# Max pooling over a graph: run ends from counts, 20 pools instead of 21, list steps from the fourth chunk

### What does this kernel compute?

```python
def _pool_max(h, edge_src, edge_dst):
    pooled = jax.ops.segment_max(h[edge_src], edge_dst, num_segments=N)
    cnt = jax.ops.segment_sum(jnp.ones((edge_dst.shape[0],), h.dtype), edge_dst, num_segments=N)
    return jnp.where((cnt > 0)[:, None], pooled, jnp.zeros((), h.dtype))
...
h1 = jax.nn.relu(embeddings @ Wp1.T + bp1)
p1 = _pool_max(h1, edge_src, edge_dst)
x = jax.nn.relu(jnp.concatenate([embeddings, p1], axis=1) @ Wm1.T + bm1)
p2 = _pool_max(x, edge_src, edge_dst)
y2 = jax.nn.relu(jnp.concatenate([x, p2], axis=1) @ Wm2.T + bm2)
x = _layernorm(y2 + x, ln2_g, ln2_b)
p3 = _pool_max(x, edge_src, edge_dst)
...
```

### What does the change do?

- Five pools of two tiles instead of four, so 20 pools and 160 chunks a layer. The key by which two edges are seen to share destination and pool is exact in 16 bits (destination x 20 + pool).
- An edge left in a pool's place carries, above its 9-bit pick, how many list entries stand before it. VectorE unpacks picks and counts, takes the minimum of the counts over the pools for each destination, and the running minimum from the next destination on; the run's end is the entry before that. One transpose carries it over partitions. A plain store and a load replace the 136 scatters of ends.
- `STEADY` (chunks over which the list's steps are spread) is 120 of 160 chunks, was 108 of 168. `LAG` in the first layer is 4 chunks, was 45.

```diff
-PAIRS = 4
+PAIRS = 5
...
+PICK_BITS = 9
+NOTHING = float((1 << 24) - 1)
...
-        STEADY = 108
-        LAG = (45, 0, 0)
+        STEADY = 3 * NCHUNK // 4
+        LAG = (4, 0, 0)
...
             # GpSimd, take_list
-            pool.dma_start(idx_f[:, :], IL[0:CELLS, :].rearrange("(p c) o -> p (c o)", p=P)).then_inc(idx_in, 16)
+            pool.dma_start(idx_f[:, :, :], IL[0:CELLS, :].rearrange("(g p c) o -> p g (c o)", g=NPOOL, p=P)).then_inc(idx_in, 16)
...
-                for t in range(T):
-                    pool.indirect_dma_start(out=ENDT, out_offset=bass.IndirectOffsetOnAxis(ap=end_idx[:, t:t + 1], axis=0),
-                                            in_=list_pos[:, t:t + 1], in_offset=None).then_inc(ends_left, 16)
-                pool.wait_ge(ends_left, 16 * T)
+                pool.wait_ge(ends_made, 1)
+                pool.dma_start(ENDT.rearrange("(p c) o -> p (c o)", p=P), ends[:, 1, :]).then_inc(ends_left, 16)
+                pool.wait_ge(ends_left, 16)
...
             # VectorE, edges: the value left carries a count
+            v.tensor_scalar(eq[:, :], rests[:, :], float(1 << PICK_BITS), float((1 - LIST0) << PICK_BITS), ALU.mult, ALU.add)
...
+            link(v.tensor_tensor(il_val[:, :], il_val[:, :], eq[:, :], ALU.add))
...
             # VectorE, take_list
-                v.tensor_copy(idx_b[:, :], idx_f[:, :]).then_inc(idx_ready, 1)
+                link(v.tensor_copy(idx_i[:, :, :], idx_f[:, :, :]))
+                picks = idx_f[:, :, :].bitcast(I32)
+                link(v.tensor_scalar(picks, idx_i[:, :, :], (1 << PICK_BITS) - 1, None, ALU.bitwise_and))
+                v.tensor_copy(idx_b[:, :, :], picks).then_inc(idx_ready, 1)
+                link(v.tensor_scalar(idx_i[:, :, :], idx_i[:, :, :], PICK_BITS, None, ALU.logical_shift_right))
+                link(v.tensor_copy(idx_f[:, :, :], idx_i[:, :, :]))
+                v.memset(from_on[:, :, NT:], NOTHING)
+                link(v.tensor_reduce(first_of[:, :], idx_f[:, :, :].rearrange("p g c -> p c g"), AX.X, ALU.min))
+                link(v.tensor_tensor(from_on[:, 0, 0:NT], first_of[:, :], from_on[:, 0, NT:], ALU.min))
+                by, at = 1, 0
+                while by < NT:
+                    link(v.tensor_tensor(from_on[:, 1 - at, 0:NT], from_on[:, at, 0:NT], from_on[:, at, by:by + NT], ALU.min))
+                    by, at = 2 * by, 1 - at
...
-                v.tensor_tensor(listF[:, 0:T], own, list_dst[:, 2:T + 2], ALU.not_equal)
...
-                link(v.tensor_tensor(last_of[:, :], own, list_junk[:, :], ALU.subtract))
-                link(v.tensor_tensor(last_of[:, :], last_of[:, :], listF[:, 0:T], ALU.mult))
-                v.tensor_tensor(end_idx[:, :], last_of[:, :], list_junk[:, :], ALU.add).then_inc(list_ready, 1)
...
             # VectorE, before the batch norm
-            v.tensor_copy(whole_row[:, :], bank[0][:, 0:P]).then_inc(whole_ready, 1)
+            v.tensor_copy(whole_row[:, :], bank[0][:, 0:P])
+            link(v.tensor_tensor(before[:, :], before[:, :], ident[:, :], ALU.add))
+            v.scalar_tensor_tensor(out=fix_old[:, 0:P], in0=before[:, :], scalar=NOTHING, in1=bank[0][:, P:2 * P],
+                                   op0=ALU.mult, op1=ALU.max).then_inc(whole_ready, 1)
+            v.wait_ge(whole_ready, 1)
+            link(v.tensor_reduce(later_on[:, 0:1], fix_old[:, 0:P], AX.X, ALU.min))
+            link(v.tensor_tensor(later_on[:, 1:2], later_on[:, 0:1], col[:, 6:7], ALU.min))
+            link(v.tensor_scalar(ends[:, 0, :], from_on[:, 1, 1:NT + 1], later_on[:, 1:2], None, ALU.min))
+            v.tensor_tensor(ends[:, 1, :], ends[:, 0, :], first_of[:, :], ALU.is_gt)
+            link(v.tensor_scalar(ends[:, 0, :], ends[:, 0, :], -1.0 - NONE_ROW, None, ALU.add))
+            link(v.tensor_tensor(ends[:, 1, :], ends[:, 1, :], ends[:, 0, :], ALU.mult))
+            v.tensor_scalar(ends[:, 1, :], ends[:, 1, :], float(NONE_ROW), None, ALU.add).then_inc(ends_made, 1)
...
             # TensorE, before the second product
+            pe.transpose(bank[0][:, P:2 * P], from_on[:, 1, 0:1].to_broadcast([P, P]), ident[:, :]).then_inc(whole_T, 1)
```

More of the change, by code:

```diff
@@ L49 @@
 CELLS = NPOOL * NP
+PICK_BITS = 9
+NOTHING = float((1 << 24) - 1)
+NO_DST = NP + 1
+assert (NO_DST + 1) * NPOOL < 1 << 16
 LIST0 = CELLS + 1
@@ L64 @@
 PAD_KEY = float(NP << DBITS)
-ENDS = NP + 2 + CAP
 WIDTH = 392
@@ L85, in build @@
     O = nc.dram_tensor("picks", (NP, CHUNKS * CHUNK), BF16, kind="Internal").ap()
-    ENDT = nc.dram_tensor("list_ends", (ENDS, 1), F32, kind="Internal").ap()
+    ENDT = nc.dram_tensor("list_ends", (NP, 1), F32, kind="Internal").ap()
     SLOW = [nc.dram_tensor(f"slow_max_{l}", (NP, D), F32, kind="Internal").ap() for l in range(LAYERS3)]
@@ L177, in build @@
         seg, last_of = sb("seg", [P, T]), in_parts("last_of", [P, T])
[L178 to L181, removed]
+        end_f = sb("end_f", [P, NT])
+        idx_f, idx_b = in_parts("idx_f", [P, NPOOL, NT]), in_parts("idx_b", [P, NPOOL, NT], BF16)
+        idx_i = in_parts("idx_i", [P, NPOOL, NT], I32)
+        first_of, from_on = in_parts("first_of", [P, NT]), in_parts("from_on", [P, 2, 2 * NT])
+        later_on, ends = sb("later_on", [P, 2]), sb("ends", [P, 2, NT])
         carry_mask = sb("carry_mask", [P, 1])
@@ L305, in build @@
         absent_in, absent_ready = sem("absent_in"), sem("absent_ready")
-        ends_left, ends_in, ends_ready = sem("ends_left"), sem("ends_in"), sem("ends_ready")
+        ends_made, ends_left, ends_in, ends_ready = (sem(n) for n in ("ends_made", "ends_left", "ends_in", "ends_ready"))
         whole_T, whole_ready = sem("whole_T"), sem("whole_ready")
@@ L427, in build, with slot_of @@
         TURNED = {turn_at(t): t for t in range(NT)}
-        assert NCHUNK % C_SLOTS == 0
+        def slot_of(n):
+            return n % NCHUNK % C_SLOTS
         POOL_OF = {t: g for g, ts in enumerate(POOLS) for t in ts}
@@ L479, in _ @@
                 sp.dma_start(IL[cell:cell + 1, :], guards[0:1, g:g + 1]).then_inc(il_zeroed, 16)
-            sp.dma_start(ENDT[0:NP, :].rearrange("(p c) o -> p (c o)", p=P), none[:, :]).then_inc(il_zeroed, 16)
             for l in range(LAYERS3):
@@ L494, in _ @@
             sp.wait_ge(zero_row_in, 16 * LAYERS3)
-            sp.wait_ge(il_zeroed, 16 * 5)
+            sp.wait_ge(il_zeroed, 16 * 4)
             sp.wait_ge(need_ready, 2)
@@ L590, in _ @@
             pool.memset(RT[:, :, :], -BIG)
-            pool.memset(empty[:, :], 512.0)
+            pool.memset(empty[:, :], NOTHING)
             pool.memset(pad_keys[:, :], PAD_KEY)
             pool.memset(guards[:, 0:1], -float(1 << DBITS))
-            pool.memset(guards[:, 1:2], PAD_KEY + (1 << DBITS))
-            pool.memset(none[:, :], -1.0).then_inc(fills_ready, 1)
+            pool.memset(guards[:, 1:2], PAD_KEY + (1 << DBITS)).then_inc(fills_ready, 1)
             pool.memset(row0[:, :], 0.0).then_inc(pool_const, 1)
@@ L611, in _ @@
             pool.iota(mark_i[:, :], pattern=[[0, 1]], base=127 + P // 2 - 1, channel_multiplier=-1)
-            pool.iota(end_idx[:, :], pattern=[[1, T]], base=0, channel_multiplier=T)
             pool.iota(listI[:, 0:1], pattern=[[0, 1]], base=0, channel_multiplier=-1)
@@ L680, in leave_edges @@
             def leave_edges():
-                pool.wait_ge(il_zeroed, 16 * 5)
+                pool.wait_ge(il_zeroed, 16 * 4)
                 pool.wait_ge(left_ready, 1)
@@ L690, in take_list @@
                 pool.wait_ge(left_ready, 1)
-                pool.wait_ge(il_zeroed, 16 * 5)
+                pool.wait_ge(il_zeroed, 16 * 4)
                 pool.dma_start(listF[:, :], bass.AP(tensor=IL.tensor, offset=IL.offset + CELLS, ap=[[T, P], [1, T + 2]])
                                ).then_inc(list_in, 16)
-                pool.dma_start(idx_f[:, :], IL[0:CELLS, :].rearrange("(p c) o -> p (c o)", p=P)).then_inc(idx_in, 16)
+                pool.dma_start(idx_f[:, :, :], IL[0:CELLS, :].rearrange("(g p c) o -> p g (c o)", g=NPOOL, p=P)).then_inc(idx_in, 16)
                 pool.wait_ge(idx_ready, 1)
-                pool.dma_start(IDX.rearrange("g n -> (g n)").rearrange("(p c) -> p c", p=P), idx_b[:, :]).then_inc(idx_stored, 16)
+                pool.dma_start(IDX.rearrange("g (p c) -> p g c", p=P), idx_b[:, :, :]).then_inc(idx_stored, 16)
                 pool.wait_ge(list_ready, 1)
-                for t in range(T):
-                    pool.indirect_dma_start(out=ENDT, out_offset=bass.IndirectOffsetOnAxis(ap=end_idx[:, t:t + 1], axis=0),
-                                            in_=list_pos[:, t:t + 1], in_offset=None).then_inc(ends_left, 16)
-                pool.wait_ge(ends_left, 16 * T)
-                pool.dma_start(end_f[:, :], ENDT[0:NP, :].rearrange("(t p) o -> p (t o)", p=P),
+                pool.wait_ge(ends_made, 1)
+                pool.dma_start(ENDT.rearrange("(p c) o -> p (c o)", p=P), ends[:, 1, :]).then_inc(ends_left, 16)
+                pool.wait_ge(ends_left, 16)
```

(41 more changed lines are left out.)

### What does the profiler show before the change?

One profiled execution on the slowest core, in us unless ns is written; L12 is line 12 of the kernel. 1 busy time (PEld: TensorE's weight loads), 2 busy tenths in 40 slices (PEclk: granted clock), 3 DMA queues, 4 the chain that ended last, 5 costly groups with the idle time before them and its releaser, 6 DMA issues. The chain is left out here.

```text
span 2420.7 us, 35018 instructions
## 1 busy us (share of the span) xinstructions
PE 2080.6 (86%) x12071; PEld 1551.1 (64%) x12071; DVE 1509.3 (62%) x2844; ACT 579.2 (24%) x1195; POOL 1460.1 (60%) x1439
## 2 busy tenths in 40 slices
PE   1988899899799998989967997778987989999994
PEld 1877688788789997888845553337653565543343
DVE  8998811114644547433353579992699975689775
ACT  0001100000454434555444322212110022010015
POOL 1777777776777777777077727755567134467121
PEclk9968999999899998999978999999999999999997
DMA  8771034425455554555412448984677424567302
GB/s 332 279 246 37 2 127 146 136 84 156 125 155 137 137 136 116 154 140 137 118 53 75 144 183 296 328 279 140 224 251 268 154 92 149 200 212 256 103 29 69
DMA packets 168074, 387.53 MB, mean 160 GB/s; under 512 B 50269, under 2 KB 74951, under 8 KB 164716
## 3 DMA queue, kind: packets, MB, share of 16 engines
q1 hardware_dynamic: 114764, 320.30, 39.8%
q0 software_dynamic: 53152, 65.14, 9.9%
HBM read 256.02 MB, written 129.29 MB: 159 GB/s over the span
## 5 line engine op out<-in xcount | busy, mean ns | idle before, releaser
L1897 PE MATMUL bank<-o_ring,h_parts 128*128 128x392 bf16 x3600 | 668.6, 333 | 73.6 <-DVE XA L1231 44.0
L1897 PEld LDWEIGHTS bank<-o_ring,h_parts 128*128 128x128 bf16 x3600 | 330.2, 98 | 387.7 <-issue 97.3
L710 POOL DMA_INDIRECT rings<-pool_in,list_src x408 | 404.6, 992 | 281.1 <-DVE rings L1243 164.3
L1231 DVE TENSOR_TENSOR XA<-bank,XA 128x784 f32<-128x784 f32 x480 | 462.2, 970 | 118.7 <-PE bank L1897 118.1
L685 POOL DMA_INDIRECT places_and_list<-il_val,il_idx x392 | 453.8, 1158 | 134.9 <-issue 128.6
L626 POOL DMA_INDIRECT adjacency<-total,place_i x392 | 375.7, 958 | 147.2 <-issue 117.4
L1021 DVE TENSOR_TENSOR lo_ring<-a_ring,hi_ring 128x640 fp32r<-128x640 f32 x250 | 204.1, 825 | 268.7 <-ACT x_hi_ring L1445 264.5
L1756 PE MATMUL bank<-hi_ring,x_hi_ring 128*128 128x320 f32 x1000 | 236.2, 318 | 20.6 <-DVE lo_ring L1021 14.2
L1439 ACT ACTIVATE hi_ring<-a_ring 128x640 fp32r<-128x640 f32 x250 | 184.4, 737 | 226.8 <-DMA a_ring<-adjacency 199.9
L1758 PE MATMUL bank<-lo_ring,x_hi_ring 128*128 128x320 f32 x1000 | 233.4, 316 | 0.0
L1760 PE MATMUL bank<-hi_ring,x_lo 128*128 128x320 f32 x1000 | 232.9, 315 | 0.0
(11 more groups left out here) (276 smaller groups left out, 2634.2 us busy)
## 6 DMA issues: line engine op xcount, KB each, us to landing
a_ring<-adjacency SPq DMA_DIRECT2D x315, 320.0 KB
running_max<-rings SPq DMA_DIRECT2D x102, 512.0 KB, 3.5
adjacency<-AT SPq DMA_DIRECT2D x25, 1600.0 KB, 13.6
o_ring<-picks SPq DMA_DIRECT2D x50, 784.0 KB, 6.0
o_ring<-places SPq DMA_DIRECT2D x25, 784.0 KB, 6.4
picks<-o_ring SPq DMA_DIRECT2D x25, 784.0 KB, 5.2
a_ring_b<-adjacency SPq DMA_DIRECT2D x60, 320.0 KB, 4.5
rings<-pool_in,list_src POOLq DMA_INDIRECT x408, 4.2
```

The costliest lines, as they stand in the source:

```text
L710: pool.indirect_dma_start(out=g_ring[:, u, :], out_offset=None, in_=H[l], in_offset=bass.IndirectOffsetOnAxis(ap=list_src[:, t:t + 1], axis=0)
L1231: v.tensor_tensor(run, got, run, ALU.max).then_inc(chunk_free, 1)
L1897: last = pe.matmul(out[o], h_parts[:, m % H_SLOTS, part, f * P:(f + 1) * P], o_ring[:, m % O_SLOTS, cols[o]], start=l < 2 and part == 0 an ...
```

### How fast was the old version?

| quantity | value |
|---|---|
| median time | 2421.47 us |
| profiled execution, time / span | 2422.2 us / 2420.7 us |
| TensorE matmul busy | 2080.6 us (86%) |
| VectorE busy | 1509.3 us (62%) |
| GpSimd busy | 1460.1 us (60%) |
| ends' scatter, line 699, GpSimd, x136 | 133.5 us busy |
| list gathers, line 710, GpSimd, x408 | 404.6 us busy |
| max of a chunk, line 1231, VectorE, x480 | 462.2 us busy |
| pick matmuls, line 1897, TensorE, x3600 | 668.6 us busy |
| granted TensorE clock, mean | 0.946 of full speed |

### Faster or slower?

New time over old: 0.9919, so faster.

The changed kernel took 2402.85 us (median of five, 2396.26 to 2405.47), the kernel before 2421.47 us beside it; the ratio is 0.9919, 95% interval 0.9897 to 0.9941. It is about 19 us faster, by 0.8%. The profiled executions have spans of 2420.7 us before and 2395.2 us after.

A forecast was written before the change was run, and what follows sets the result against it. VectorE was taken to bound the first pooling layer's stretch with list steps, TensorE the third layer. The terms summed as -19 - 4 - 2 + 5 = -20 us, giving 2401 us, range 2387 to 2412.

The forecast's parts named there:

- list steps absorbed in VectorE's idle time: First pooling layer: about 41 of 136 list steps, 19.6 us, move into the pools of two tiles; 11 us absorbed in idle time.
- fewer maxima: First pooling layer: eight chunks fewer take 7.8 us off VectorE, of which 4 us was counted.
- a wait that goes: End of the first pooling layer: the list ends well before the last chunk, so the 4.42 us wait for its first end tile goes.
- 2 us in the second: Second pooling layer: a gain of about 2 us.
- 4 us in the third: Third pooling layer, bound by TensorE: 16 of 336 matmuls with the absent row go, 4 us.
- added passes: Before the batch norm on VectorE: new unpacking, minima and counts, less four list operations, add about 5 us on the path.
- strongest counter-case: Pools of two tiles: VectorE waits in order for delayed gathers, TensorE runs out of slots; 2430 us; slower given 0.06.

### Why was the prediction right, and which terms were not?

**The outcome and its cause.** Forecast were 2401 us and a gain of 20 us: 19 us in the first pooling layer (11 us of list steps absorbed in VectorE's idle time, 4 us for fewer maxima, 4.4 us for a wait that goes), 2 us in the second and 4 us in the third, less 5 us for added passes. Measured were 2402.85 us and 19 us. That the sum held is in good part luck, as its errors nearly cancel. By the traces the first layer gained 9.1 us (306.9 to 300.0 us for chunks and ends, 37.8 to 35.6 us for its 25 end tiles), 10 us less than forecast; the chunks of the second and third gained 4.7 and 6.8 us, 5.5 us more; and 3.3 us were lost before the batch norm, 1.7 us less. These add up to 17.3 us; what is missing to 19 us is less than the spread between runs.

The main cause is two things together. One is the longer spread of the list's steps: with the steps over 103 instead of 120 chunks and all else as in the changed kernel, the three layers' chunks grew by 6.9, 2.2 and 1.6 us, and the kernel took 2414.19 us. The other is the pools: with four of two tiles again, layers 2 and 3 grew by 2.4 and 5.3 us, layer 1 by nothing, and the kernel took 2411.78 us. Together that is 6.9, 4.6 and 6.9 us, where the change had gained 6.9, 4.7 and 6.8 us. (Shares of about 2 us are no firmer than that: two kernels with the same pools and spread differ by 1.7 us in layer 2.) The counts that replace the scatter gain nothing by themselves: that part of the change alone took 2426.85 us, ratio 1.0033 to the kernel before. They permit an earlier start of the list, and going from chunk 29 to chunk 4 is worth 6.6 us in the traces (304.0 to 300.0 us, and 38.2 to 35.6 us for the end tiles).

**Right: the wait for the ends.** The prediction took 4.4 us for the first end tile. From the last max of layer 1 to its first end tile on TensorE it was 4.6 us before and is 0.3 us now. Beyond that the 25 tiles went 2.2 us faster, as five of them are there beforehand; with the list begun at chunk 29 they took 38.2 us again.

**Wrong: that the pools of two tiles absorb list steps.** The prediction moved 41 steps out of the saturated stretch and counted 11 us of them as absorbed in VectorE's idle time, and 4 us for the fewer maxima: 15 us. From first pick matmul to last max, layer 1 gained 2.6 us (302.3 to 299.7 us). Undoing the fifth pair left the layer at 299.8 us, so the 4 us for fewer maxima were not there; and with the list begun at chunk 29 the same stretch took 296.0 us, so 28 steps in the pools of two tiles cost 3.7 us more than at the end of the list. The step that failed is that idle time was taken as free. It stands at one place: VectorE comes to the picks of the next pool behind chunk 1 and there waits for a chain that starts only when the matmuls of the pool before are done. In it SyncE loads a row of places for each of the two tiles, ScalarE shifts it to the tile's own numbers (the move), and VectorE turns it into the 0/1 matrix (the pick); then come the second tile's move and pick. Here is that chain in the changed kernel, from the timeline of SyncE, ScalarE, VectorE and TensorE:

```profile
1350.09 8.12 PE L1925 MATMUL bank<-o_ring,h_parts 128*128 128x392 bf16 x48
...
1351.45 0.32 SPq L581 DMA_DIRECT2D running_max<-rings  x1
1351.88 1.08 SPq L552 DMA_DIRECT2D o_ring<-places  x2
...
1358.88 2.91 ACT L1578 ACTIVATE o_ring<-o_ring,neg_own 128x3136 bf16<-128x3136 bf16 x1 [17.58 <-DMA o_ring<-places]
1358.91 2.15 PE L1925 MATMUL bank<-o_ring,h_parts 128*128 128x392 bf16 x12
...
1361.83 0.98 DVE L1285 TENSOR_SCALAR o_ring<-o_ring 128x3136 bf16<-128x3136 bf16 x1 [6.58 <-ACT o_ring L1578]
...
1363.49 2.89 ACT L1578 ACTIVATE o_ring<-o_ring,neg_other 128x3136 bf16<-128x3136 bf16 x1
...
1366.42 0.98 DVE L1285 TENSOR_SCALAR o_ring<-o_ring 128x3136 bf16<-128x3136 bf16 x1 [3.28 <-ACT o_ring L1578]
...
1368.04 0.96 DVE L1260 TENSOR_TENSOR XA<-bank,XA 128x784 f32<-128x784 f32 x1
...
1369.06 4.10 PE L1925 MATMUL bank<-o_ring,h_parts 128*128 128x392 bf16 x12 [8.00 <-DVE XA L1260]
...
1373.20 0.97 DVE L1260 TENSOR_TENSOR XA<-bank,XA 128x784 f32<-128x784 f32 x1 [0.30 <-PE bank L1925]
```

The load is issued at 1351.88 us, the move starts 7.0 us later, and both picks are done at 1367.4 us. Meanwhile TensorE fills its three slots and then stands 8.00 us. What VectorE has to do for the waiting chunks afterwards, list steps included, is then paid in full before the next load can start: about nine steps in a pool, 0.4 us each from start to start, are 3.6 us, and the pool went from 21.1 us to 25.2 and 24.4 us. Two other things in these lines are not the reason. In this first pool the load also stood behind a store of the list in SyncE's order, 2.9 us after the matmuls had ended (1349.0 us); in the next two, which end the two lengths just given, it followed them by 0.1 to 0.2 us. And the 12 matmuls after the wait ran at a lower clock (4.10 us, against 2.15 us for the 12 before it), but VectorE waited only 0.30 us for them. What the waits leave of TensorE shows in the windows 1340 to 1400 us of the kernels before and after, and of a run that differs from the changed kernel in one thing, that VectorE makes these picks behind chunks 3 and 5 instead of both behind chunk 1:

```profile
1340.00:1400.00 60.00, 55.19 (x313) 32.90 (x312) 37.36 (x52) 18.82 (x17) 42.92 (x41) 1.00 0.48 169
```
```profile
1340.00:1400.00 60.00, 46.61 (x246) 26.99 (x244) 39.49 (x65) 14.72 (x13) 20.44 (x19) 0.91 0.51 182
```
```profile
1340.00:1400.00 60.00, 56.37 (x326) 34.48 (x324) 48.52 (x78) 18.90 (x17) 25.73 (x23) 1.00 0.69 245
```

TensorE issued 313 matmuls in 60 us before and 246 after; with the same list steps but the waits moved it issued 326, and VectorE did 48.52 us of work instead of 39.49 us. That run took 2383.13 us with 282.8 us in layer 1, so the place of the wait, and not the transfers or VectorE's work, is what kept the steps from being absorbed. The lines above show what VectorE's order costs: during its 6.58 us before the pick, a chunk already multiplied lay in PSUM (the third 12 of the 48 matmuls from 1350.09 us), and its max came at 1368.04 us, after both picks. The Trainium skill says in "TensorE: Matmul & The Clock Gate", section "Architectural detail", that ScalarE and VectorE are "strict FIFO", while TensorE's queue can pull weight loads ahead of matmuls; for VectorE the trace agrees, by that max at 1368.04 us.

The prediction's strongest counter-case named this chain of events (waits in program order, finished chunks held, TensorE out of slots) but with waits for gathers delayed by traffic, and at 2430 us. VectorE waited for no gather between 1325 and 1440 us of the changed kernel. Its waits are for the picks, 29.4 us in all there; they are there without any list step too, and the steps add 3 to 4 us to each of the pools.

**Too small: layers 2 and 3.** Forecast were 2 and 4 us, measured 4.7 and 6.8 us. The 16 matmuls with the absent row gave what was counted: 84.4 us for 336 became 80.4 us for 320, 4.0 us, and undoing the fifth pair cost layer 3 5.3 us. What was not counted is the spread: over 103 chunks, layer 2 takes 2.2 us and layer 3 1.6 us more. Why it matters there is not shown. In layer 2 of the kernel before, VectorE was busy 48.60 of 50 us with list steps (from 1850 us) and still 47.78 of 50 us behind the list (from 1900 us), so it is not plainly idle time behind the list that thinner steps use; and layer 3 is TensorE's throughout.

**Right in the work, not on the path: the added passes.** Forecast 5 us on the path, measured 3.3 us. VectorE's work there did grow by about 5 us, but before the change VectorE had stood 2.14 us for TensorE's transpose in front of the batch norm, and now it stands 0.32 us: 1.8 us of the new work fill a wait that the prediction had not counted. Five passes over 500 columns take 0.41 to 0.42 us each as estimated; one minimum over the pools takes 1.10 us, more than twice a pass over the same 500 columns. The Trainium skill calls the reduction, in "VectorE: DVE Perf Modes", section "Rules for kernel authors", the slowest VectorE operation; the trace agrees for this one, which reads 20 columns lying 25 apart for each result, but a reduction over 136 adjacent columns took 0.29 us beside 0.30 us for an operation on two inputs of 136.

**What stays open.** The 4.6 us by which the graph layers ended earlier in the profiled run was not pinned down; in five other runs with that code (two of them with the old key) the same point came at 1197.4 to 1205.2 us, so it is taken as spread between executions. How much of layer 1's gain is the spread and how much the start is not separable: the longer spread with the list begun at chunk 29 gave 2.9 us (304.0 against 306.9 us), the start at chunk 4 with 103 chunks gave 0.0 us (306.9 us), and both together 6.9 us. Nor was it run how much the scatter itself allows: in the kernel before, its first gather came at 1387.87 us, 56 us after the first pick matmul, and in the run with the list begun at chunk 29 the first step came 81 us after that point. So the new pools and spread, with a start near chunk 29, may well have been possible without the counts, which then cost 3.3 us for the 6.6 us of the earlier start.

### What carries over to other kernels?

Idle time of an engine is room for other work only if the work can be done during the wait. Look at which instruction the idle time stands before, and what in the engine's order is ready but behind it. If the wait is a chain that begins after the engine's own last work, work added behind the wait lengthens the period in full; move the wait to where its data are there, then fill the gap. And when a change forbids nothing but permits an earlier start, time the start, the spread and the permission apart: here the permission alone made the kernel slower by 0.3%.

### What was not expected of the hardware?

When TensorE was held up in the pools of two tiles, its mean granted clock in that window fell too, from 1.00 to 0.91 (1340 to 1400 us, TensorE busy 55.19 and 46.61 of 60 us), and it was 1.00 again when the wait was moved (56.37 us busy). The fall is a spell at the lower of the two levels (1.2 instead of 2.4 GHz) behind the stand: the 12 matmuls after TensorE had stood 8.00 us took 4.10 us, the 12 before it 2.15 us.

The 25 end tiles of layer 2 have the same code in all seven traces, but their time goes with the clock granted in them: 49.9 to 50.4 us at 0.93 to 0.94 (the changed kernel, the list from chunk 29, the later picks), 51.9 and 52.4 us at 0.90 and 0.88 (the counts alone, the kernel before), 53.7 us at 0.85 (four pairs, 103 chunks). Traces with the same pools and spread fall together, so the clock there may follow from the work ahead of these tiles, and the 2.0 us between before and after may belong to the change; no run separates this. Whoever compares two traces should compare the clock of a stretch before its time is put down to an edit in that stretch.
